# Sparse attention block on eight cores: own values copied to their queries inside SBUF, instead of probabilities shifted by TensorE

**Profile.** The page is one execution under the profiler, slowest core; times in us unless marked ns, Lnnn a source line. Parts: engine busy times, 40 slices in busy tenths (PEclk is TensorE's granted clock), DMA queues, the critical chain, the costliest instruction groups (busy, mean ns, idle before and its releaser), DMA issues.

```text
span 77.6 us, 1340 instructions; the slowest of 8 cores (74.4 to 77.6 us)
## 1 busy us (share of the span) xinstructions
PE 67.9 (87%) x474; PEld 53.6 (69%) x474; DVE 55.9 (72%) x162; ACT 29.2 (38%) x55; POOL 42.2 (54%) x53
## 2 busy tenths in 40 slices
PE   3993099999999399999969999999999999989950
PEld 1330099987897299845325799979988997869730
DVE  1026750287948999899998599999998635988840
ACT  0610011694799739926030735210040046182200
POOL 2005136057472998994910799999999920600000
PEclk9999755599999999999999999999999999999998
DMA  0879718999984100000000000000000000000034
GB/s 9 175 118 304 249 33 190 272 221 322 368 199 122 26 13 0 0 0 0 0 8 0 0 0 0 0 0 8 0 0 4 0 0 0 4 0 13 0 135 135
DMA packets 4858, 5.69 MB, mean 73 GB/s; under 512 B 1129, under 2 KB 3698, under 8 KB 4850
## 3 DMA queue, kind: packets, MB, share of 16 engines
q1 hardware_dynamic: 4018, 4.54, 21.7%
q10 hardware_dynamic: 832, 1.05, 5.3%
HBM read 5.06 MB, written 0.52 MB: 72 GB/s over the span
## 4 chain that ended last, share of the span: by engine, by line
PE 44%; DVE 21%; ACT 15%; DMA 11%; issue 4%; POOLq 1%; ACTq 1%; POOL 0%; DVEq 0%
DMA wmod_sb<-in_wmod 11%; PE pQ L960 8%; DVE prod L616 5%; PE pS L816 5%; PE pA L972 4%; ACT hT_hi L404 3%; PE pA L960 3%; PE pA L864 3%; ACT pA L410 3%; PE pS L938 3%; PE pQ L864 2%; PE pQ L1003 2%; DVE prod L658 2%; PE pS L896 2%; PE pA L842 2%
## 5 line engine op out<-in xcount | busy, mean ns | idle before, releaser
L531 DVE BATCH_NORM_STATS2 bn<-xs 128x6 f32<-128x256 f32 x12 | 4.3, 414 | 6.8 <-DMA xs<-in_x 6.8
L658 DVE TENSOR_TENSOR prod<-pS,vals 128x512 f32<-128x512 f32 x15 | 9.2, 683 | 0.0
L344 POOL TENSOR_TENSOR prod<-probs,vals 128x512 f32<-128x512 f32 x8 | 9.1, 1168 | 0.0
L616 DVE TENSOR_TENSOR prod<-pQ,keys_own 128x512 f32<-128x512 f32 x14 | 8.9, 681 | 0.0
L960 PE MATMUL pQ<-circ_sb,prod 128*128 128x128 f32 x66 | 7.9, 273 | 0.0
L337 POOL TENSOR_TENSOR prod<-queriesT,keys_back 128x512 f32<-128x512 f32 (+1 forms) x6 | 7.1, 1201 | 1.3 <-ACT keys_back L397 1.3
L307 POOL TENSOR_TENSOR vareps<-mv,lnc 128x2 f32<-128x2 f32 (+2 forms) x7 | 1.5, 217 | 11.4 <-DVE mv L534 11.4
L960 PEld LDWEIGHTS pQ<-circ_sb,prod 128*128 128x128 f32 x66 | 7.4, 142 | 0.1
L329 POOL TENSOR_TENSOR wqkv_lo<-wqkv_sb,wqkv_hi 128x512 fp32r<-128x512 f32 x3 | 3.8, 1282 | 6.2 <-ACT wqkv_hi L416 4.7
L922 PE MATMUL pS<-prod,sel_sb 128*32 128x256 f32 x96 | 6.4, 385 | 0.9 <-DVE prod L616 0.9
L337 POOL TENSOR_TENSOR prod<-queriesT,keys_own 128x512 f32<-128x512 f32 (+1 forms) x5 | 5.8, 1183 | 1.5 <-DVE xhat L540 1.5
(11 more groups left out here) (137 smaller groups left out, 170.9 us busy)
## 6 DMA issues: line engine op xcount, KB each, us to landing
xs<-in_x SPq DMA_DIRECT2D x2, 512.0 KB, 6.8
wmodT_sb<-in_wmodT SPq DMA_DIRECT2D x1, 1024.0 KB, 10.8
xs<-in_x SPq DMA_DIRECT2D x2, 256.0 KB, 5.9
wmod_sb<-in_wmod ACTq DMA_DIRECT2D x1, 512.0 KB, 8.3
wqkv_sb<-in_wqkv ACTq DMA_DIRECT2D x1, 512.0 KB, 8.4
wqkv_sb<-in_wqkv SPq DMA_DIRECT2D x1, 256.0 KB, 7.3
wproj_sb<-in_wproj SPq DMA_DIRECT2D x1, 256.0 KB
wbase_sb<-in_wbase SPq DMA_DIRECT2D x1, 256.0 KB
```

Source lines behind the costliest of these rows:

```text
L344: g_.tensor_tensor(prod[h][k][:, :].rearrange("p (a d) -> p a d", d=DH), probs[h][:, k, :].unsqueeze(2).broadcast_to([P, PH, DH]), values_ ...
L531: ins = v.bn_stats(bn[:, i, t, :], src[:, t, :])
L616: v.tensor_tensor(prod[h][k][:, :].rearrange("p (a t) -> p a t", a=HALVES), pQ[:, :, h * PW:(h + 1) * PW], keys, ALU.mult).then_inc(qkv_do ...
L658: v.tensor_tensor(prod[h][k][:, :].rearrange("p (a d) -> p a d", d=DH), pr.unsqueeze(2).broadcast_to([P, PH, DH]), values_at(h, k), ALU.mult)\
```

**Old kernel.**

| | before |
|---|---|
| median of 3 runs | 78.88 us (78.51 to 79.21) |
| the profiled execution's own time | 79.5 us |
| span of its slowest core | 77.6 us |
| TensorE matmul busy | 67.9 us (87%) |
| VectorE busy | 55.9 us (72%) |
| GpSimd busy | 42.2 us (54%) |
| mean DMA rate over the span | 73 GB/s |
| highest DMA rate in one of 40 slices | 368 GB/s |

**Task.**

```python
B, T, C = x.shape            # 2, 2048, 256; 16 heads of 16
qkv = (x @ W_qkv + b_qkv).reshape(B, T, 3, H, Dh)
q, k, v = ...                # each (B, H, T, Dh)
attn = jnp.einsum('bhtd,bhsd->bhts', q, k) * scale
attn = jnp.where(mask[None, None], attn, -jnp.inf)   # s = t - {0, 1, 2, 4, ..., 1024}
attn = jax.nn.softmax(attn, axis=-1)
out = jnp.einsum('bhts,bhsd->bhtd', attn, v)
...
out @ W_proj + b_proj
```

**Modification.** The products of the eight shifted distances are now formed at the query. The sync engine copies the own values inside SBUF to `vals_at`, one copy for each of seven distances and each half (14 copies), with the rows moved down by the shift; the rows that no value reaches are set to zero at the start by GpSimd and VectorE. `shift_probs` is gone from TensorE, and `attend` transposes with a plain identity. VectorE's normalisation is two instructions now, one for the four distances of GpSimd (in SBUF), one that writes the eight others to PSUM. To make room for `vals_at`, three groups of tiles share memory: scores with a modulation weight, four products with another modulation weight, and gates with gate columns.

```diff
--- before.py
+++ after.py
@@ -72,6 +72,7 @@
 
 PV_ORDER = [[0, 1, 8, 2, 3, 4, 5, 9, 6, 7, 11], [0, 1, 2, 8, 3, 4, 5, 6, 9, 7, 11]]
 PRESUMMED = [9, 10]
+AFTER_SUMS = [(1, 10), (1, 11), (0, 11), (1, 6)]
 PV_V = list(range(NV))
 PV_P = list(range(NV, ND))
 
@@ -107,12 +108,23 @@
         keys_own = sb("keys_own", [P, HALVES, PAD + CW])
         keys_back = sb("keys_back", [P, HALVES, BACK_SLOTS * P])
         vals = sb("vals", [P, SLOTS * D])
-        prod = [[sb(f"prod{h}_{k}", [P, HALVES * PW]) for k in range(ND)] for h in range(PARTS)]
-        scoresT = [sb(f"scoresT{h}", [P, 512]) for h in range(PARTS)]
+
+        vals_at = sb("vals_at", [P, NV - 1, OWN * D])
+
+        wmod_home = sb("wmod_home", [P, 1024])
+        wmod_sb = wmod_home[:, :].rearrange("p (k n) -> p k n", k=HALVES)
+        scoresT = [wmod_home[:, h * 512:(h + 1) * 512] for h in range(PARTS)]
+        wmodT_home = sb("wmodT_home", [P, 2048])
+        wmodT_sb = wmodT_home[:, :].rearrange("p (c n) -> p c n", c=MC)
+        prod = [[None if (h, k) in AFTER_SUMS else sb(f"prod{h}_{k}", [P, HALVES * PW]) for k in range(ND)]
+                for h in range(PARTS)]
+        for i, (h, k) in enumerate(AFTER_SUMS):
+            prod[h][k] = wmodT_home[:, i * 512:(i + 1) * 512]
         probs = [sb(f"probs{h}", [P, ND, PH]) for h in range(PARTS)]
         smax = [sb(f"smax{h}", [P, 2, PH]) for h in range(PARTS)]
         ssum = [sb(f"ssum{h}", [P, 2, PH]) for h in range(PARTS)]
         gcols = sb("gcols", [P, 2 * HALVES, P])
+        gates = gcols[:, :, :].rearrange("p (v k) n -> p v (k n)", v=2)
         xb = xs[:, BACK_SLOTS:SLOTS, :]
 
         def per_piece(name, shape):
@@ -143,8 +155,6 @@
         zsum = [sb(f"zsum{h}", [P, 2, PT]) for h in range(PARTS)]
 
         warm_sb = sb("warm_sb", [P, 512], BF16)
-        wmod_sb = sb("wmod_sb", [P, HALVES, 2 * D])
-        wmodT_sb = sb("wmodT_sb", [P, MC, D])
         wqkv_sb = sb("wqkv_sb", [P, HALVES, 3 * D])
         bqkv_sb = sb("bqkv_sb", [P, 3 * HALVES])
         wdown_sb = sb("wdown_sb", [P, HALVES, NA])
@@ -154,7 +164,7 @@
         bproj_sb = sb("bproj_sb", [P, D])
         rb_sb = sb("rb_sb", [P, E])
         lower_sb = sb("lower_sb", [P, E, E])
-        circ_sb = sb("circ_sb", [P, 2 * P])
+        ident_sb = sb("ident_sb", [P, P])
         sel_sb = sb("sel_sb", [P, 4, 32])
         mask_sb = sb("mask_sb", [ND, CW], BF16)
         maskrow_sb = sb("maskrow_sb", [ND, 2, P], BF16)
@@ -165,7 +175,6 @@
         mcols = sb("mcols", [P, MC])
         gsign = sb("gsign", [P, 2 * HALVES])
         gabs = sb("gabs", [P, 2 * HALVES])
-        gates = sb("gates", [P, 2, D])
 
 
         pS = [bank(f"pS{h}") for h in range(PARTS)]
@@ -202,8 +211,10 @@
         hi_done, lo_done, whi_done, wlo_done = (sem(n) for n in ("hi_done", "lo_done", "whi_done", "wlo_done"))
         qkv_done, qkp_done, scores_full, scoresT_done, stok_full = (sem(n) for n in (
             "qkv_done", "qkp_done", "scores_full", "scoresT_done", "stok_full"))
-        ssub_done, exp_done, probs_done = (sem(n) for n in ("ssub_done", "exp_done", "probs_done"))
-        shifted, queries_done = sem("shifted"), sem("queries_done")
+        ssub_done, exp_done, probs_done, kprobs_done = (sem(n) for n in (
+            "ssub_done", "exp_done", "probs_done", "kprobs_done"))
+        queries_done, zero_done = sem("queries_done"), sem("zero_done")
+        moved = [sem(f"moved{h}") for h in range(PARTS)]
         pvv_done, pvp_done, presum_done, attn_full, attnT_done = (sem(n) for n in (
             "pvv_done", "pvp_done", "presum_done", "attn_full", "attnT_done"))
         y_full, x1_done, h2_full, h2T_done, down_full = (sem(n) for n in (
@@ -238,6 +249,8 @@
         def values_at(h, k):
 
 
+            if 0 < k < NV:
+                return vals_at[:, k - 1, h * PT * D:(h + 1) * PT * D].rearrange("p (a d) -> p a d", d=DH)
             slot = BACK_SLOTS + h * PT - (DIST[k] if k >= NV else 0)
             return vals[:, slot * D:(slot + PT) * D].rearrange("p (a d) -> p a d", d=DH)
 
@@ -267,7 +280,7 @@
 
             load_x(0)
             load_x(1)
-            sp.dma_start(circ_sb[:, :], circ).then_inc(ld_ident, 16)
+            sp.dma_start(ident_sb[:, :], circ[:, 0:P]).then_inc(ld_ident, 16)
 
             sp.wait_ge(ld_mod, 16)
             load_x(2)
@@ -284,6 +297,14 @@
                              (rb_sb[:, :], rb.rearrange("(a n) -> a n", a=1).broadcast_to([P, E])),
                              (lower_sb[:, :, :], lower)):
                 sp.dma_start(dst, src).then_inc(ld_ffn, 16)
+
+            sp.wait_ge(zero_done, NV - 1)
+            for h in range(PARTS):
+                sp.wait_ge(val_read, VALS.index((OWNG, h)) + 1)
+                at = slice(h * PT * D, (h + 1) * PT * D)
+                own = slice((BACK_SLOTS + h * PT) * D, (BACK_SLOTS + (h + 1) * PT) * D)
+                for k in range(1, NV):
+                    sp.dma_start(vals_at[SHIFT[k]:P, k - 1, at], vals[0:P - SHIFT[k], own]).then_inc(moved[h], 16)
             for i, (h, t, n) in enumerate(PIECES):
                 sp.wait_ge(out_done, i + 1)
                 sp.dma_start(out_v[:, h * PT + t:h * PT + t + n, :], out_sb[i][:, :, :]).then_inc(stored, 16)
@@ -330,6 +351,8 @@
                     .then_inc(wlo_done, 1)
 
             def qk_product(h, k):
+                if (h, k) in AFTER_SUMS:
+                    pool.wait_ge(mcols_done, MC)
                 pool.wait_ge(keyq_read, key_fills(h, k))
                 pieces = key_columns(h, k)
                 dst = prod[h][k][:, :].rearrange("p (a t) -> p a t", a=HALVES)
@@ -356,6 +379,8 @@
             g_.memset(keys_own[:, :, 0:PAD], 0.0).then_inc(const_done, 1)
             for h in range(PARTS):
                 g_.memset(lora[h][:, :, NG:NG + 1], 1.0).then_inc(const_done, 1)
+            for k in range(1, 5):
+                g_.memset(vals_at[0:SHIFT[k], k - 1, :], 0.0).then_inc(zero_done, 1)
             pool.wait_ge(const_done, 3 + PARTS)
             for i, (_, n) in enumerate(LN_SLOTS):
                 rstd_of(i, n)
@@ -641,23 +666,24 @@
                 steps[0] += 1
                 v.reciprocal(ssum[h][:, 1, :], ssum[h][:, 0, :]).then_inc(dve_step, 1)
                 dve.wait_ge(dve_step, steps[0])
-                v.tensor_tensor(probs[h][:, :, :], probs[h][:, :, :],
-                                ssum[h][:, 1, :].unsqueeze(1).broadcast_to([P, ND, PH]), ALU.mult)\
+
+                v.tensor_tensor(probs[h][:, NV:ND, :], probs[h][:, NV:ND, :],
+                                ssum[h][:, 1, :].unsqueeze(1).broadcast_to([P, NP, PH]), ALU.mult)\
                     .then_inc(probs_done, 1)
+                v.tensor_tensor(pK[h][:, 0:NV * PH].rearrange("p (k g) -> p k g", k=NV), probs[h][:, 0:NV, :],
+                                ssum[h][:, 1, :].unsqueeze(1).broadcast_to([P, NV, PH]), ALU.mult)\
+                    .then_inc(kprobs_done, 1)
 
             def pv_products(h, ks):
+                dve.wait_ge(kprobs_done, h + 1)
                 for k in ks:
-                    if h == 0 and k == 0:
-                        dve.wait_ge(probs_done, 1)
-                        dve.wait_ge(val_read, value_fills(0, 0))
-                        pr = probs[0][:, 0, :]
+                    if k == 0:
+                        dve.wait_ge(val_read, value_fills(h, 0))
                     else:
-                        dve.wait_ge(shifted, h + 1)
-                        dve.wait_ge(val_read, value_fills(h, 0))
-                        pr = pK[h][:, k * PH:(k + 1) * PH]
+                        dve.wait_ge(moved[h], 16 * (NV - 1))
                     v.tensor_tensor(prod[h][k][:, :].rearrange("p (a d) -> p a d", d=DH),
-                                    pr.unsqueeze(2).broadcast_to([P, PH, DH]), values_at(h, k), ALU.mult)\
-                        .then_inc(pvv_done, 1)
+                                    pK[h][:, k * PH:(k + 1) * PH].unsqueeze(2).broadcast_to([P, PH, DH]),
+                                    values_at(h, k), ALU.mult).then_inc(pvv_done, 1)
 
             def residual(i):
                 h, t, n = PIECES[i]
@@ -743,6 +769,8 @@
                                 x1[i][:, :, :], ALU.add).then_inc(out_done, 1)
 
             v.memset(warm_sb[:, :], 0.0).then_inc(warm_set, 1)
+            for k in range(5, NV):
+                v.memset(vals_at[0:SHIFT[k], k - 1, :], 0.0).then_inc(zero_done, 1)
             stats_slots(0)
             silu_columns()
             stats_slots(1)
@@ -799,7 +827,7 @@
         @block.tensor
         def _(pe):
             t_ = nc.tensor
-            ident = circ_sb[:, 0:P]
+            ident = ident_sb[:, :]
 
             def warm_up():
 
@@ -930,15 +958,6 @@
                     ins = t_.transpose(pS[h][:, n * P:(n + 1) * P], scoresT[h][:, n * P:(n + 1) * P], ident)
                 ins.then_inc(stok_full, 1)
 
-            def shift_probs(h):
-
-
-                pe.wait_ge(probs_done, h + 1)
-                for k in range(1 - h, NV):
```

(13 more changed lines are left out.)

**Effect.** Run time went up by 13.2%.

| | before | after |
|---|---|---|
| median | 78.75 us (78.51 to 79.21, 4 runs) | 89.50 us (89.30 to 90.83, 4 runs) |
| ratio of the two, 95% interval | | 1.132 (1.125 to 1.139) |
| span of the slowest core | 77.6 us | 89.0 us |
| TensorE matmul busy | 67.9 us (87%) | 69.3 us (78%) |
| VectorE busy | 55.9 us (72%) | 58.0 us (65%) |

The changed kernel is 13% slower. In some executions the cores of one die run at a lower granted clock than the others and take some per cent longer; medians count every execution and ratios only the rest, so that a ratio can lie lower than two medians suggest. The profiled execution after took 90.83 us, before 79.5 us.

What follows compares the result with a forecast made beforehand. TensorE was taken as the limit where the change acts, with late second-half copies then delaying the last sum from 63.8 to near 69.5 us (plus 5.7 us), and 1 to 3 us more for the clock: 86 us, range 79 to 93.

Steps and rivals of the forecast that it cites:

- The cause it named: Copies inside SBUF: row counts like 127 spread unevenly over DMA engines, 192 rows on the busiest per half; chance of slower 0.77.
- The landing time: Second half's copies, needed at about 54.6 us: predicted to land at 58 to 68 us, likely 62.
- the rate of the busiest engine: DMA of the copies: one engine at 20 to 27 GB/s, so 15 to 20 us per half for 0.39 MB.
- From landing to the last sum: After the second half's landing: products, sums and first part's projection need about 7.5 us, last sum near 69.5 instead of 63.8.
- The clock's part: TensorE waiting for the late copies: its granted clock may fall again, costing 1 to 3 us more.
- The gain from TensorE's missing shifts: TensorE's sums: both shifts vanish (second half's 1.97 us), but VectorE's and GpSimd's products then pace, leaving 1 to 1.5 us.
- the other side: Rival case: copies spread over all engines, shifts are pure gain, kernel ends at about 77.4 us; chance of faster 0.16.
- The second normalising instruction: VectorE's normalisation split in two: predicted to cost about 0.2 us per half.
- The zeroing: Setting unreached rows to zero at the start: predicted to fit into early idle time.

**Why the prediction was right, and which of its terms were off.**

**The cause it named is the cause.** The forecast was 86 us (79 to 93) against 78.9 us, on the ground that the copies of 127, 126, 124 and 120 rows do not spread evenly over 16 DMA engines, and that the second half's copies therefore land after their products want them. The changed kernel took 89.5 us, 1.132 of the time before. With the same bytes cut into copies of 112 rows plus the rest it took 1.002 of the time before, so the late copies are worth the whole 13%. With only the copies of 127 rows left whole it took 1.065. In the changed kernel's trace VectorE waits 10.5 us for the second half's values, and for long stretches before the landing the DMA share is 0.07, one engine of 16, at 22 to 26 GB/s, where 160 to 250 GB/s flow once the copies are cut. The Trainium skill, "DMA: Bandwidth & Descriptors", in the section "Why a DMA increments its semaphore by 16 and not by 1", states that a copy issued from the sync queue uses the largest number of engines, at most 16, that divides the slowest dimension of both sides, and gives 127 partitions as a case of one engine; the share of 0.07 and the effect of cutting 127 into 112 and 15 agree with it.

**The landing time was taken too early for the slowest core.** The prediction let the second half land at 58 to 68 us, likely 62; it landed at 60.6 to 65.1 us on the eight cores, and the last of them sets the kernel's time. The term off is the rate of the busiest engine: its 384 rows of 2 KB, 0.79 MB, needed 39.0 us from the first issue at 26.1 us to 65.1 us, 20.1 GB/s on the average, at the lower end of the assumed 20 to 27. (The wait began at 54.6 us as foreseen, though after seven products and not six: the one for distance 0 reads no copy.) Alone, one engine moved 25 GB/s; while others worked beside it (215 GB/s at a DMA share of 0.83) the mean per busy engine was 215/(0.83 * 16) = 16 GB/s.

**From landing to the last sum: 7.5 us were estimated, and it holds at full clock.** With TensorE kept busy by 30 dummy matmuls in the wait, 7.7 us passed from landing to last sum on the slowest core. In the changed kernel it was 10.1 us.

**The clock's part was right in kind and size.** 1 to 3 us were expected on top. The granted clock fell to 0.50 while TensorE stood idle for 9.3 us, and the projection of the first part took 3.41 us instead of 1.97 us. The difference of 10.1 and 7.7 us is 2.4 us; in whole kernels the ratio came down from 1.132 to 1.102 with the dummy matmuls, though the last copy landed earlier in that run as well. The forecast of 86 us left 1.4 us for the clock (78.9 and 5.7 us make 84.6) beside a landing 3.1 us too early. The 1.0 us and the 3.1 us together cover the 3.5 us by which 86 fell short, and a little more, because they are read from an execution that took 90.8 us.

**The gain from TensorE's missing shifts was over-estimated, and so was the other side.** The prediction counted 1 to 1.5 us of gain, and 77.4 us should the copies land in time. With the copies cut the ratio was 1.002: no gain. The step that failed is the assumption that TensorE's saved time stays saved. Without the shifts TensorE has a gap of 2.25 us in the first half's sums, and on several cores the granted clock then falls to 0.50 for the sums behind the gap (38 of them in 6.26 us, where 42 took 4.62 us before). On those cores 14.4 to 14.8 us pass from the first half's softmax sum to the first projection, against 14.0 us before and 13.6 us on the cores of the same execution that keep full clock. With the copies left out altogether both kinds of core show nearly the same times (14.5 to 14.9 and 13.6 us), so it isn't the traffic of the copies. With ten dummy matmuls in the gap the clock stayed at 1.00 on all cores in this stage and the kernel took 0.992 of the time before (0.987 to 0.997).

**The second normalising instruction was put too low.** Even at full clock the stage is 0.4 us shorter, not 1 to 1.5. 3.6 us of TensorE's work were taken from it, but VectorE, which then paces it, got 0.5 us more to do. The prediction put the second normalising instruction at about 0.2 us per half. It cost next to nothing in the first half and 1.0 us in the second, where it took 1.28 us instead of 0.42 us while GpSimd was forming its products. TensorE's gap ends only when the product behind this instruction is there, so the instruction also lengthens the gap. What the kernel would take with it at 0.42 us was not measured.

**Not the cause.** The issue on the sync engine: it took 29.7 us for 14 copies, but 16.1 us for 22 once they were cut. Copies disturbing VectorE: its products took 680 ns with them and 683 ns before. The zeroing and whatever else the change moved ahead of the attention sums: with the copies cut and the gap filled, the first half's softmax sum starts at 39.3 to 43.2 us on the eight cores, and before it started at 40.5 to 43.6 us.

**What to carry to other kernels.**

Look at the row count of every copy before counting its bytes: here one copy of 127 rows per half, left whole, made the kernel 6.3% slower than two copies of 112 and 15 rows did. And when work is taken off an engine whose next work waits for another engine, the time saved becomes a gap, which on TensorE can be paid back at half clock; the gain is at most what the pacing engine leaves, here 0.4 us of 3.6 us. So price what the change adds to the pacing engine with care, and beside what else runs at that moment: one instruction of VectorE cost 0.42 us in one half and 1.28 us in the other.

**What was not expected of the hardware.**

- A loaded DMA engine holds up the issuing engine too. In the changed kernel the issue right behind each copy of 127 rows took 5.5 us and 10.4 us, and the issue behind each copy of 124 rows 2.5 us, beside 0.6 to 0.8 us for most. With the copies cut none took over 1.5 us.
- A gap of 2.25 us on TensorE, in its wait for VectorE's product, was followed by a granted clock of 0.50 on three of eight cores in one execution with cut copies and on six of eight without copies, while the other cores, with the same gap, stayed at 1.00. Which core falls was not found out.
- A VectorE instruction that reads two tiles in SBUF and writes 128x256 numbers to PSUM took 0.42 us in the first half and 1.28 us in the second, where GpSimd forms products at the same time, on all eight cores of three kernels. That the products of GpSimd are the reason was not tested by itself.
